# First cross attention of a decoder: packed transposes, values brought by DMA, and a new division of the softmax over ScalarE, GpSimd and VectorE

**Profile.** The page is one execution under the profiler, slowest core; times in us unless marked ns, Lnnn a source line. Parts: engine busy times, 40 slices in busy tenths (PEclk is TensorE's granted clock), DMA queues, the critical chain, the costliest instruction groups (busy, mean ns, idle before and its releaser), DMA issues. The chain is left out here.

```text
span 2177.0 us, 52954 instructions
## 1 busy us (share of the span) xinstructions
PE 1971.8 (91%) x18311; PEld 1402.0 (64%) x18311; DVE 1444.8 (66%) x3032; ACT 1142.9 (52%) x2079; POOL 773.3 (36%) x737
## 2 busy tenths in 40 slices
PE   7999689999979999999997999989999999994764
PEld 6999556667644444444445774458888888883543
DVE  5777589999944445545546964447777777774575
ACT  5777468888843333333335643345566666652233
POOL 1111256666623333333333420014444444441120
PEclk9999779999989999999999989999999999995776
DMA  4522300000014112111110007752222222221002
GB/s 170 146 39 39 81 19 8 7 9 7 3 39 159 45 78 78 42 75 78 73 45 1 0 2 299 304 189 86 85 84 84 76 82 84 84 61 50 1 9 69
DMA packets 124598, 157.09 MB, mean 72 GB/s; under 512 B 6556, under 2 KB 112284, under 8 KB 114716
## 3 DMA queue, kind: packets, MB, share of 16 engines
q1 hardware_dynamic: 123804, 155.67, 22.0%
q10 hardware_dynamic: 720, 0.46, 0.1%
HBM read 107.06 MB, written 49.05 MB: 72 GB/s over the span
## 5 line engine op out<-in xcount | busy, mean ns | idle before, releaser
L1485 POOL TENSOR_TENSOR e_pn<-e_p,e_rc 128x1232 f32<-128x1232 f32 x64 | 219.6, 3431 | 178.5 <-DVE e_rc L1718 178.5
L849 POOL TENSOR_TENSOR c_gu<-c_tb,c_sg 128x512 f32<-128x512 f32 x128 | 162.1, 1266 | 330.7 <-PE c_ps_y L894 164.1
L983 ACT ACTIVATE c_sg<-c_ps_a 128x512 f32<-128x512 f32 x160 | 95.6, 597 | 238.3 <-PE c_ps_b L879 238.1
L1570 PE MATMUL e_ps<-e_vo,EW 128*128 128x128 f32 x1280 | 175.3, 277 | 2.9 <-ACT EW L1638 2.9
L670 ACT ACTIVATE b_pT<-b_ps_t 77x512 f32<-77x512 f32 x256 | 145.0, 591 | 59.5 <-PE b_ps_t L602 54.7
L1539 PE MATMUL e_ps<-cT,e_g 128*128 (+1 forms) x1024 | 166.8, 296 | 5.2 <-ACT EW L1625 5.2
L878 PE MATMUL c_ps_a<-c_h,w_c_w 128*128 128x512 f32 x320 | 166.7, 603 | 0.0
L1638 ACT ACTIVATE EW<-e_ps 128x512 f32<-128x512 f32 (+1 forms) x192 | 99.9, 523 | 123.6 <-PE e_ps L1559 123.6
L879 PE MATMUL c_ps_b<-c_h,w_c_w 128*128 128x512 f32 x320 | 164.3, 595 | 0.0
L894 PE MATMUL c_ps_y<-c_gu,w_c_w 128*128 128x512 f32 x320 | 163.3, 592 | 0.5 <-POOL c_gu L849 0.5
L1570 PEld LDWEIGHTS e_ps<-e_vo,EW 128*128 128x128 f32 x1280 | 160.3, 193 | 3.8 <-issue 3.8
(11 more groups left out here) (383 smaller groups left out, 4347.9 us busy)
## 6 DMA issues: line engine op xcount, KB each, us to landing
e_vo<-vo_dram SPq DMA_DIRECT2D x64, 640.0 KB, 4.5
vo_dram<-e_vb SPq DMA_DIRECT2D x38, 1024.0 KB, 3.9
c_cb<-cb_dram SPq DMA_DIRECT2D x32, 1024.0 KB, 5.5
XT<-xT_dram SPq DMA_DIRECT2D x1, 3584.0 KB, 12.2
a_xa<-x_dram SPq DMA_DIRECT2D x1, 3584.0 KB, 22.0
sums_dram<-a_xa SPq DMA_DIRECT2D x14, 256.0 KB, 3.7
X<-sums_dram SPq DMA_DIRECT2D x7, 512.0 KB
CTX<-ctx_dram SPq DMA_DIRECT2D x1, 2464.0 KB
```

Of the source, the lines that this page charges most:

```text
L849: nc.gpsimd.tensor_tensor(gu[:, i % GR, :], tb[:, i % 2, :], sg[:, q, :], ALU.mult).then_inc(gp_sb, 1)
L1485: nc.gpsimd.tensor_tensor(pn[:, s % 2, 0:SC, :], p[:, s % 2].rearrange("p h k -> p k h"), rc[:, s % 2].unsqueeze(1).to_broadcast([S, SC, H ...
L1570: last = nc.tensor.matmul(ps_y[:, 0:D], pT[:, s % 2, j, :], vo[:, s, j, :], start=j == 0, stop=j == PC - 1)
```

**Old kernel.**

- Time, median of 3 runs: 2184.08 us (2181.83 to 2185.2)
- The profiled execution: 2178.81 us, its span 2177.0 us
- Phase b in the trace: from 263.5 us to about 623 us of the span
- Engines over the span: PE 91%, DVE 66%, ACT 52%, POOL 36%
- Window 400 to 500 us, all of it in phase b: PE 94.96, DVE 92.65, ACT 81.15, POOL 67.77 us busy, granted clock 1.00

**Task.**

```python
v = jnp.einsum('nlhd,ed->nlhe', v, Wv)
k = jnp.einsum('nlhd,ed->nlhe', k, Wk)
q = jnp.einsum('nlhd,ed->nlhe', q, Wq)
energy = jnp.einsum('nqhd,nkhd->nhqk', q, k)
energy = jnp.where(mask == 0, jnp.float32(-1e+20), energy)
attention = jax.nn.softmax(energy / np.sqrt(EMBED).astype(np.float32), axis=3)
out = jnp.einsum('nhql,nlhd->nqhd', attention, v).reshape(N, q_len, EMBED)
return out @ Wo.T + bo
```

**Change tried.**

- The probabilities of an item lie as one row of 16 x 77 = 1232 numbers, padded to 10 blocks of 128. TensorE transposes 10 blocks of 128 columns in place of 16 of 77, and ScalarE copies them out in three pieces (512, 512 and 256 columns) in place of four of 512.
- The values are laid out ahead as block tiles that match these blocks (13 pieces of 32 columns for an item), and a DMA brings 128 x 416 numbers per item into one of four buffers. The resident tile of the context and GpSimd's placing of it are gone; the product takes 13 matmuls of 128 rows in place of 16.
- The last bank (heads 12 to 15) is handled by ScalarE alone: four exponentials straight from PSUM with the negated maximum as bias, each with its sum by the accumulator output. VectorE still takes the maxima of all 16 heads, and subtracts only for 12. The mask matmul into the last bank waits for these exponentials.
- GpSimd adds the two halves of the keys of 12 heads (38 + 38, and one left over), and VectorE sums 39 numbers a head in place of 77.
- The copy of the attention product moves from ScalarE to VectorE. The output matmul of an item is done one step later (n-5), right behind the scores of n; VectorE's residual and statistics of n-5 now stand between the sums of n-2 and the maximum of n.
- The scale goes into a weight, and the block diagonal weights come ready made.

```diff
+def attended():
+
+
+    last = lambda t: -(-308 * (t + 1) // 128)
+    chunks = [list(range(308 * t // 128, last(t))) for t in range(4)]
+    return [(c[i], t, i == 0, i == len(c) - 1) for i in range(max(map(len, chunks))) for t, c in enumerate(chunks) if i < len(c)]
+
+
...
     N = B
-    plan = Steps(N, 4, 4, 8, unroll=4)
+    plan = Steps(N, 4, 5, 8, unroll=4)
     PW = 2 * SC
     MC = 8
+    PB, HK = 10, H * SC
+    TG = ((0, 4), (4, 8), (8, 10))
+    VH = 12
+    PIECES = attended()
     scale = 1.0 / float(np.sqrt(D))
...
+        p = f.sb("p", [S, 4, PB * 128])
         rs = f.sb("rs", [S, 2, H])
         rc = f.sb("rc", [S, 2, H])
-        vpad = f.sb("vpad", [128, 2, 544])
-        pT = f.sb("pT", [128, 2, 4, 4, S])
+        hs = f.sb("hs", [S, 2, VH, SC // 2 + 1])
+        vb = f.sb("vb", [128, 4, len(PIECES) * 32])
+        pT = f.sb("pT", [128, 2, PB, S])
         oT = f.sb("oT", [D, 2, S])
...
+
+            def values(n, s):
+                done(sp, o_ps, n - 4, 4)
+                src = dram["ctxb"][bass.ds(n * 128, 128), :] if not isinstance(n, int) else dram["ctxb"][128 * n:128 * n + 128, :]
+                sp.dma_start(vb[:, s, :], src).then_inc(vb_in[s], 16)
 
             def step(n, s):
...
                         context(n + 4, s)
+                if plan.has(n):
+                    values(n, s)
             plan.run(sp, step)
...
-            pool.wait_ge(cst, 2)
+            nc.gpsimd.memset(p[:, :, HK:PB * 128], 0.0).then_inc(cst, 1)
...
+            def halves(n, s):
+                done(pool, p_sb, n)
+                done(pool, rs_sb, n - 2)
+                ph = p[:, s, 0:VH * SC].rearrange("p (h k) -> p h k", k=SC)
+                half = SC // 2
+                nc.gpsimd.tensor_tensor(hs[:, s % 2, :, 0:half], ph[:, :, 0:half], ph[:, :, half:2 * half], ALU.add)
+                nc.gpsimd.tensor_copy(hs[:, s % 2, :, half:half + 1], ph[:, :, 2 * half:SC]).then_inc(hs_sb, 1)
+
             def normalize(n, s):
                 done(pool, rc_sb, n)
-                nc.gpsimd.tensor_tensor(p[:, s], p[:, s], rc[:, s % 2].unsqueeze(2).to_broadcast([S, H, SC]),
+                ph = p[:, s, 0:HK].rearrange("p (h k) -> p h k", k=SC)
+                nc.gpsimd.tensor_tensor(ph, ph, rc[:, s % 2].unsqueeze(2).to_broadcast([S, H, SC]),
                                         ALU.mult).then_inc(pn_sb, 1)
-
-            def values(n, s):
-                done(pool, o_ps, n - 2)
-                dst = vpad[0:SC, s % 2, :].rearrange("p (j w) -> p j w", w=136)[:, :, 0:128].rearrange("p j (g w) -> p j g w", w=32)
-                src = st.CTX[:, n, :].rearrange("p (g j d) -> p j g d", j=4, d=HD)
-                nc.gpsimd.tensor_copy(dst[:, :, :, 0:HD], src).then_inc(v_sb, 1)
 
             def step(n, s):
                 if plan.has(n + 2):
                     keys(n + 2, (s + 2) % 4)
+                if plan.has(n - 1):
+                    halves(n - 1, (s - 1) % 4)
                 if plan.has(n - 2):
                     normalize(n - 2, (s - 2) % 4)
-                if plan.has(n - 3):
-                    values(n - 3, (s - 3) % 4)
                 if plan.has(n + 4):
                     bias(n + 4, s)
             plan.run(pool, step)
...
             def keys(n, s):
                 done(pe, x_sb, n - 2)
@@ -586,6 +607,8 @@
                 done(pe, kbd_sb, n)
                 done(pe, sub_sb, n - 1)
                 for r in range(4):
+                    if r == 3:
+                        done(pe, e3_sb, n - 1)
                     nc.tensor.matmul(ps_s[:, r, 0:4 * SC], identb[:], mb[:, n, :].unsqueeze(1).to_broadcast([S, 4, SC]),
                                      start=True, stop=False)
                 for r in range(4):
@@ -593,32 +616,36 @@
                                             kbd[32 * r:32 * r + 32, s % 2].rearrange("p j k -> p (j k)"), start=False, stop=True)
                     last.then_inc(s_ps, 1)
 
-            def turn_p(n, s, j):
-                if j == 0:
+            def turn_p(n, s, c):
+                if c == 0:
                     done(pe, pn_sb, n)
-                if not isinstance(n, int) or 4 * n + j >= 2:
-                    pe.wait_ge(t_sb, n * 4 + (j - 1))
-                for g in range(4):
-                    last = nc.tensor.transpose(ps_t[:, j % 2, S * g:S * g + S], p[:, s, 4 * g + j, :], st.ident[:])
+                if not isinstance(n, int) or 3 * n + c >= 2:
+                    pe.wait_ge(t_sb, n * 3 + (c - 1))
+                a, b = TG[c]
+                for j in range(a, b):
+                    last = nc.tensor.transpose(ps_t[:, (3 * s + c) % 2, S * (j - a):S * (j - a) + S], p[:, s, 128 * j:128 * j + 128],
+                                               st.ident[:])
                 last.then_inc(t_ps, 1)
 
             def attend(n, s):
-                done(pe, v_sb, n)
+                pe.wait_ge(vb_in[s], 4 * n + (16 - 4 * s))
                 done(pe, r_sb, n - 1)
-                pe.wait_ge(t_sb, n * 4 + 4)
-                for j in range(4):
-                    for g in range(4):
-                        last = nc.tensor.matmul(ps_o[32 * g:32 * g + 32, 0:S], vpad[:, s % 2, 128 * j + 32 * g:128 * j + 32 * g + 32],
-                                                pT[:, s % 2, j, g, :], start=j == 0, stop=j == 3)
-                last.then_inc(o_ps, 1)
+                pe.wait_ge(t_sb, n * 3 + 3)
+                for i, (c, t, first, final) in enumerate(PIECES):
+                    last = nc.tensor.matmul(ps_o[32 * t:32 * t + 32, 0:S], vb[:, s, 32 * i:32 * i + 32], pT[:, s % 2, c, :],
+                                            start=first, stop=final)
+                    if final:
+                        last.then_inc(o_ps, 1)
 
             def output(n, s):
                 done(pe, oT_sb, n)
-                nc.tensor.matmul(ps_o[:, 256:256 + D], oT[:, s % 2, :], wvo[:], start=True, stop=True).then_inc(y_ps, 1)
+                nc.tensor.matmul(ps_o[:, 384:384 + D], oT[:, s % 2, :], wvo[:], start=True, stop=True).then_inc(y_ps, 1)
 
             def step(n, s):
                 if plan.has(n):
                     scores(n, s)
+                if plan.has(n - 5):
+                    output(n - 5, (s - 5) % 4)
                 if plan.has(n - 3):
                     turn_p(n - 3, (s - 3) % 4, 0)
                     turn_p(n - 3, (s - 3) % 4, 1)
@@ -630,16 +657,12 @@
                     turn(n + 3, (s + 3) % 4)
                 if plan.has(n - 3):
                     turn_p(n - 3, (s - 3) % 4, 2)
-                if plan.has(n - 4):
-                    output(n - 4, s)
-                if plan.has(n - 3):
-                    turn_p(n - 3, (s - 3) % 4, 3)
             plan.run(pe, step)
 
         @block.scalar
         def _(act):
             act.wait_ge(w_ps, 2)
-            nc.scalar.activation(gt[:], ps_x[:, 0:D], ACT.Copy).then_inc(w_sb, 1)
+            nc.scalar.activation(gt[:], ps_x[:, 0:D], ACT.Copy, scale=scale).then_inc(w_sb, 1)
...
             def exps(n, s):
                 done(act, sub_sb, n)
-                flat = p[:, s].rearrange("p h k -> p (h k)")
-                nc.scalar.activation(flat, flat, ACT.Exp, scale=scale).then_inc(p_sb, 1)
-
-            def copy_p(n, s, j):
-                act.wait_ge(t_ps, n * 4 + (j + 1))
-                if j == 0:
-                    done(act, o_ps, n - 2)
-                nc.scalar.activation(pT[0:SC, s % 2, j].rearrange("p g q -> p (g q)"), ps_t[:, j % 2, :], ACT.Copy).then_inc(t_sb, 1)
-
-            def outputs(n, s):
-                done(act, o_ps, n)
-                done(act, y_ps, n - 2)
-                nc.scalar.activation(oT[:, s % 2, :], ps_o[:, 0:S], ACT.Copy).then_inc(oT_sb, 1)
+                flat = p[:, s, 0:VH * SC]
+                nc.scalar.activation(flat, flat, ACT.Exp).then_inc(p_sb, 1)
+
+            def exps_bank(n, s):
+                done(act, mx_sb, n)
+                done(act, rc_sb, n - 2)
+                done(act, t_ps, n - 4, 3)
+                for j in range(H - VH):
+                    h = VH + j
+                    last = nc.scalar.activation(p[:, s, SC * h:SC * h + SC], ps_s[:, 3, SC * j:SC * j + SC], ACT.Exp,
+                                                bias=mx[:, s % 2, h:h + 1], accum_out=rs[:, s % 2, h:h + 1])
+                last.then_inc(e3_sb, 1)
+
+            def copy_p(n, s, c):
+                a, b = TG[c]
+                act.wait_ge(t_ps, n * 3 + (c + 1))
+                if c == 0:
+                    done(act, o_ps, n - 2, 4)
+                nc.scalar.activation(pT[:, s % 2, a:b].rearrange("p j q -> p (j q)"), ps_t[:, (3 * s + c) % 2, 0:S * (b - a)],
+                                     ACT.Copy).then_inc(t_sb, 1)
 
             def step(n, s):
-                if plan.has(n - 1):
-                    exps(n - 1, (s - 1) % 4)
+                if plan.has(n - 3):
+                    copy_p(n - 3, (s - 3) % 4, 0)
                 if plan.has(n + 2):
```

(86 more changed lines are left out.)

**Forecast.** The prediction took a ring through the score banks, lengthened by output, residual and statistics, to bound phase b: 5.4 us a turn, 13 us more over 59 items, net some 9 after savings, giving 2193 us, range 2168 to 2205.

**Outcome.** The kernel now needs 0.56% more time.

| | before | after |
|---|---|---|
| Time, median of 5 | 2183.63 us (2181.83 to 2185.2) | 2195.78 us (2193.28 to 2198.37) |
| Profiled execution, span | 2178.81 us, 2177.0 us | 2198.37 us, 2196.6 us |
| Phase b in the trace | 361.5 us | 375.7 us |
| 400 to 500 us: PE, DVE, ACT, POOL busy | 94.96, 92.65, 81.15, 67.77 us | 78.36, 72.53, 75.56, 79.80 us |

The change made the kernel slower: the ratio is 1.0056, with a 95% interval of 1.0042 to 1.0071, some 12 us. (Phase b is counted from GpSimd's first instruction in it to the first instruction of the next layer norm. The profiled execution of before is faster than its five timed ones and that of after is the slowest of its five, so their spans differ by more than the medians: by 19.6 us, of which 14.1 lie in phase b.) None of the four engines is busy for more than 80% of the window from 400 to 500 us after the change.

A forecast was written before the change was run, and what follows sets the result against it.

The forecast's parts named there:

- The mechanism: Phase b: VectorE holds it before; its work falls to about 4.2 us per item, and a lengthened ring takes over; slower 0.63.
- a ring: Phase b, through the one set of score banks: subtraction, scores, maximum, subtraction; plain 4.5 us, with output, residual and statistics 5.4.
- a turn at 5.4 us: Phase b, one item's pass through the ring with output, residual and statistics in it: 5.4 us, 0.2 more than before.
- The 13 us: Phase b: the loss from turns 0.2 us longer over 59 items, before savings.
- The scores' two terms: In a phase b turn: 0.25 us to the start of the scores and 1.38 us for the scores themselves.
- The output to the residual: In a phase b turn: 0.5 us for the output; 0.53 us was read from its weight load to the residual.
- residual and statistics: In a phase b turn: VectorE's work for item n-5 ahead of maximum n, about 0.6 us.
- maximum and subtraction: In a phase b turn: VectorE's maximum and subtraction close the ring, 2.64 us.
- Savings around the loop: Memset and block masks before the first item save about 2 us; first five items, without residual, turn 0.3 us faster each.
- The other side: Phase b: output comes early or the link hides; a turn of 4.5 to 4.6 us, near 2146 us; faster had 0.22.
- the link: Phase b: output n-5 behind scores n, its residual and statistics ahead of maximum n; 0.5 plus 0.6 us a turn.

**Why the prediction was right, and which of its terms were too small.**

**The mechanism was right.** The prediction was slower, 2193 us; measured were 2195.78 us against 2183.63 before. It said that VectorE's own work held the stage before; in 200 us of that trace VectorE waits for no other engine. It said that VectorE's work would fall and cease to hold the stage, that a ring would hold it in its place (subtraction, scores, maximum, subtraction, through the one set of score banks), and that the change had put the output matmul, the residual and the statistics of an earlier item into this ring, since TensorE does them behind the scores and VectorE ahead of the maximum. This is the main cause of the outcome, and two runs show it. With nothing but the output matmul moved ahead of the scores the kernel took 2158.44 us, 37 us less than the changed kernel and 1.1% less than before. With the residual's wait on the output cut (VectorE adds the copied attention product in place of the output, so the result leaves out the output's weight) it took 2154.77 us, although that add took 755 ns in place of 292. In the changed kernel VectorE waits 1.17 us an item for the output, and TensorE 1.2 us an item for the subtraction.

**What the change relieved was not what held it.** Summing all 77 keys on VectorE again, with no halves on GpSimd, left the time at 2196.91 us: 0.48 us more of VectorE's work an item went into its wait for the output. Taking VectorE's subtraction back to 16 heads, on the other hand, and ScalarE's four small exponentials out, made the usual turn 0.32 us longer, and the kernel took 2224.44 us; of these 29 us some 19 are the longer turns and 3 a lower clock of TensorE in four of them, and the rest stays open. A little more work of VectorE cost nothing in the one place and its full length in the other.

**The busy shares name no culprit.** In a window of 100 us of the changed kernel GpSimd is busy for 79.8, TensorE for 78.4 (its weight loads for 54.3), ScalarE for 75.6 and VectorE for 72.5. The Trainium skill ("Perfetto Trace Analysis", Identifying the Most-Contended Engine) says to optimize the engine with the highest occupancy first; by that rule one would have turned to GpSimd, and relieving it of its halves changed nothing. What the same page says next (Optimization Strategy), to find the gaps on an engine and what releases them, does lead to the cause here: in 200 us, 43.4 us of TensorE's gaps end with the subtraction and 42.0 us of VectorE's with the output.

**Terms that were too small.** The prediction put a turn at 5.4 us against 5.2 before; measured were 5.58 against 5.26, so the step per turn was 0.32 us and not 0.2. (The 13 us that it gave for 59 items are 11.8 at 0.2 us each.) The scores' two terms, 0.25 and 1.38 us, held: 0.26 and 1.37. The output to the residual was put at 0.5 us, from a row at the end of the pipeline, and was 0.65 in the loop; residual and statistics 0.6, and were 0.65; maximum and subtraction 2.64, and were 2.68. The first was read outside the loop. With the loop written out the turn of the changed kernel is 5.15 us and that of the kernel before 4.94, a step of 0.2 us, and the output to the residual is 0.53 us: this one term had its written-out size. The step of 0.2 us is that of the written-out kernels too, but this is in part luck, since both turns that it was the difference of, 5.4 and 5.2 us, were some 0.25 us above theirs. Why a wait costs some 0.1 us more in the loop was not taken apart. In the loop the trace has a register instruction of 64 ns on VectorE's sequencer ahead of each residual and each statistics (36 of each in 200 us), and written out it has none; no run tests whether these are the difference. That waits cost more in the loop is shown by the two written-out kernels, 2177.93 and 2168.54 us against 2195.78 and 2183.63.

**Savings around the loop.** Put at about 2 us for the start and 0.3 us for each of the first five items. The first maximum came 9.0 us after the start of the stage in place of 11.7, so the start saved 2.7; but the first five turns saved only 0.2 us together, as the first one took 6.32 us: TensorE waited 2.98 us in it for a transfer of context rows that keys are computed from. From the last maximum to the next layer norm 18.7 us passed in place of 20.0, a saving that the prediction did not have. Against a loop that lost 17 us (52 turns of 0.32) these were small, and with them phase b became 14.1 us longer in the trace.

**The other side.** The prediction gave 2146 us for the case that the link (output, residual and statistics in the ring) hides. Neither run that removed it came so low: with the output ahead a turn was 4.9 us, as copy and output now stand ahead of the scores, and with the link cut VectorE held the turn at 4.84 us.

**What to carry to other kernels.**

When an engine at its limit is relieved, look for the ring that takes over, and add it up station by station with hand-overs: here what stood in it counted in full, and what stood beside it counted nothing. The place of a short instruction in an engine's order can outweigh all the work saved: here the output matmul behind the scores put 1.30 us between scores and maximum, with 0.3 us each of residual and statistics in it, and moving it ahead of the scores gave 37 us. Take the price of a hand-over from the stretch in which it will run, since outside a loop it may be shorter.

**What was new about the hardware.**

- A wait costs more in the loop than in written-out steps: the gap between VectorE's own dependent instructions was 0.14 us against 0.03, and from the output's weight load to the residual 0.65 us passed against 0.53. The cause stays open.
- A VectorE add of 128x128 with both operands in SBUF took 755 ns in the mean (461 to 1062) in the loop of the kernel with the cut link, where GpSimd was busy for 183 of 200 us. Near the end of that stage the same add took 228 to 292 ns wherever GpSimd stood idle, as in the second and third of these lines, and 1170 ns in the first, where GpSimd was multiplying:

```profile
573.03 1.17 DVE L762 TENSOR_TENSOR X<-b_oT,X 128x128 f32<-128x128 f32 x1
...
582.56 0.23 DVE L762 TENSOR_TENSOR X<-b_oT,X 128x128 f32<-128x128 f32 x1
...
593.19 0.29 DVE L762 TENSOR_TENSOR X<-b_oT,X 128x128 f32<-128x128 f32 x1
```

With one operand in PSUM and GpSimd as busy as in the changed kernel it took 292 ns. Two operands in SBUF alone were thus not slow; together with an instruction of GpSimd that reads and writes SBUF they were. While GpSimd only filled a tile with zeros, in the kernel before, VectorE's products of two 128x128 tiles in SBUF took 284 to 291 ns. The Trainium skill ("Advanced Engine Details and Errata", GPSIMD Details) says that GpSimd shares a read and a write interface with VectorE and conflicts with its instructions of two SBUF inputs; the trace agrees where GpSimd reads as well.
- ScalarE's accumulator output is an instruction of its own, 202 ns each time: an exponential of 77 columns with its sum started every 0.30 us, so four heads took 1.33 us. They held nothing up here: in a turn of the changed kernel around 456 us they ended at 454.96, and the mask matmuls into the four banks, the last of which waits for them, ran from 454.94 to 455.66.
- With VectorE subtracting all heads, TensorE stood idle for 1.70 us once in every four turns of the loop; after four of these waits its granted clock fell from 1.00 to 0.50 (2.4 to 1.2 GHz) for about 3 us, and the turns with the lower clock were 0.7 to 0.9 us longer. After the others it stayed at 1.00, and it fell once more after a wait of 1.60 us, so the length of the wait alone does not say when the clock falls. The Trainium skill ("TensorE: Matmul & The Clock Gate", Part 1) names the same two levels and says that the clock follows how busy the array has been; the trace agrees. In the changed kernel, with the same wait at 1.4 us at most, the clock stayed at 1.00 from 293 to 641 us.
